# The head of the q, k, v stage with silu and folded biases made as rows, and the last unit's stores issued behind the barrier

## The chip, the cores and the metric

The kernel runs on one core of one Trainium2 chip. The metric is the device time of one launch in microseconds (us). The kernel before took 1349.85 us in the median of three runs (1345.46 to 1350.63).

## The reference

It is one transformer block with adaptive layer norm: x is 2 x 2048 x 256, c is 2 x 256. Cut to what matters here:

```python
mod = (silu(c) @ wmod).reshape(2, 6, 1, 256)
sa, ca, ga, sb, cb, gb = (mod[:, i] for i in range(6))
ga, gb = sign-preserving max(|g|, 0.25)
h = layernorm(x) * (1 + ca) + sa
q, k, v = split(h @ w_attn + b_attn)          # 16 heads of 16, causal softmax, then w_proj, b_proj
x = x + ga * attention(h)
h = layernorm(x) * (1 + cb) + sb
x = x + gb * ffn(h)                            # three products with blockwise fp4 rounding
```

The first stage of the kernel does not form h with its scale and shift. It folds 1 + ca into the rows of w_attn, one copy for each of the two batches, and adds a folded bias sa @ w_attn + b_attn to the product. For q both are also multiplied by 1/4.

## The kernel before, in words

Three stages follow each other, each a block of five instruction streams with a barrier at its end: front_phase (layer norm, q, k, v), attention_phase, ffn_phase. PE is TensorE, DVE VectorE, ACT ScalarE, POOL GpSimd; SP only issues DMAs.

**Head of the front stage.** wm is the first 512 columns of wmod, wa is w_attn, xg (in the buffer spare) holds x. ACT's queue loads c transposed, channel on the partition, in two DMAs of single elements (lines 379 and 381); ACT makes exp(-c), DVE makes silu into sc (345 to 347). PE multiplies sc with wm (line 420), which gives the columns of sa and ca. DVE copies them and normalises the first unit of x (314), PE transposes it (turn_h, line 430), DVE folds ca into wab (321, 322). Then PE makes the folded biases: columns for q and k, eight matmuls with 2 columns each (439), and for v a row spread over all 128 partitions, for each batch two matmuls of 256 columns (446) and one that adds the bias row (448). DVE finishes them into bqk and bv (359 to 362) and counts bias_ok. Before bias_ok, DVE doesn't take the moments of unit 1, and ACT takes no product.

**Units.** A unit n is 512 rows of x; there are 8, four for each batch. In each unit PE makes four q and k products of 512 columns (line 460), before the last of them it turns the next unit's normalised x (430), then eight v products (469). ACT, DVE and POOL split q and k into three bf16 parts (404, 331, 408, 290), DVE adds bv (340). SP stores them: two DMAs of q parts and two of k parts (239), each when POOL has made its third part, and one of v (242), when DVE has added both halves. Behind unit 4 SP waits until batch 0 is stored and issues the loads of quad 0 (four heads) for the first 512 positions (semaphore qk_in0); behind units 5 and 6 it issues 12 loads for positions 512 to 2047 (qk_in1, line 485). Each engine then goes to the barrier; SP gets there when it has issued everything of unit 7.

**Ramp.** The attention stage begins with a ramp: 69 row-maximum units, PE making scores (766, 771) in a ring of seven PSUM banks and DVE reducing them (842). The first 11 units belong to query block 0, the next wait for qk_in1. After a query block DVE has five small instructions and, some units later, copies the negated maxima (neg_rows, 859), which SP writes to DRAM (711) and reads back (713); the copy of block 1 waits until the write of block 0 has landed. Ahead of its event number 30 PE needs the rest of wmod (wm in spare, loaded at line 684). SP's stream in the ramp is v_stage (657), wm (684), then the writes and reads of neg_rows in the order of the events. Behind the ramp the scores of quad 0 begin (795).

## Time and profile before

| | before |
|---|---|
| median of three runs | 1349.85 us |
| lowest, highest | 1345.46, 1350.63 us |
| the profiled execution's own time | 1346.6 us |
| its span in the profile | 1344.9 us |
| PE busy | 1263.0 us, 94% |
| DVE busy | 1134.6 us, 84% |
| ACT busy | 730.6 us, 54% |
| POOL busy | 300.3 us, 22% |

The span runs from the first to the last instruction; the execution's own time is 1.7 us longer. Shares are means over three stages: the front stage is the first 124 us, the ramp lasts until about 168 us. All times below are microseconds from the span's start. In a timeline row the first number is the start, the second the length of the group (from its first start to its last end), x is the number of instructions. A float32 matmul of the code is two instructions in the trace, a transpose is one.

### The profile page before, as it was taken

Reading aid. Unit: us, or ns where it says so; the run is one execution under the profiler, and the core shown is the slowest. Engines: PE = TensorE matmul, PEld = TensorE weight load, DVE = VectorE, ACT = ScalarE, POOL = GpSimd, SP = SyncE. Lnnn points to the kernel's source line nnn. Section 1 sums busy time; section 2 is a strip of 40 time slices with the busy share of each in tenths; the row PEclk is TensorE's granted clock in tenths of the full one; section 3 lists DMA queues with packets and bytes.
Section 4 is the critical chain, followed back from the end, with each engine's and each line's share of the span. In section 5 each row is a group of like instructions: output and inputs, shape, how many; then the busy total and the mean of one; then the engine's idle time right before and its main releaser. Section 6 shows DMA issues by size and latency. Waiting matters only on the chain. (4 is left out here: it accounts for less than half of the span.)

```text
span 1344.9 us, 43649 instructions
## 1 busy us (share of the span) xinstructions
PE 1263.0 (94%) x18856; PEld 760.5 (57%) x18856; DVE 1134.6 (84%) x2185; ACT 730.6 (54%) x995; POOL 300.3 (22%) x358
## 2 busy tenths in 40 slices
PE   7997799999999999999999999987877999999998
PEld 4654256655655655655556655643344666667665
DVE  3775999999999999999999999998608888888884
ACT  1552066766766766766766766754842333333332
POOL 1553010010010010010010010023432433333332
PEclk9998899999999999999999999997968999999999
DMA  3689131132132131131141131000011111111100
GB/s 94 204 239 247 49 78 32 23 82 53 24 82 53 24 81 53 24 81 32 23 81 32 23 81 32 8 11 5 7 33 32 36 46 36 35 47 35 39 24 20
DMA packets 90501, 75.27 MB, mean 56 GB/s; under 512 B 42200, under 2 KB 83162, under 8 KB 90330
## 3 DMA queue, kind: packets, MB, share of 16 engines
q1 hardware_dynamic: 86618, 69.57, 20.3%
q10 hardware_dynamic: 3712, 3.15, 0.9%
q8 instruction: 141, 2.31, 0.8%
q14 instruction: 30, 0.25, 0.1%
HBM read 47.13 MB, written 25.56 MB: 54 GB/s over the span
## 5 line engine op out<-in xcount | busy, mean ns | idle before, releaser
L842 DVE TENSOR_REDUCE part_max<-banks 128x1 f32<-128x512 f32 (+3 forms) x1120 | 700.2, 672 | 52.6 <-PE banks L771 28.0
L946 ACT ACTIVATE probs<-banks 128x1024 f32<-128x1024 f32 (+3 forms) x640 | 543.0, 898 | 269.2 <-PE banks L795 268.5
L766 PE MATMUL banks<-k_in,q_in 96*32 96x512 bf16 (+3 forms) x5120 | 446.0, 355 | 35.2 <-DVE part_max L842 27.6
L795 PE MATMUL banks<-q_in,k_in 99*32 99x512 bf16 (+3 forms) x5120 | 349.3, 350 | 3.9 <-ACT probs L946 2.5
L741 PE MATMUL banks<-probs,v_in 128*32 128x256 f32 (+2 forms) x4608 | 338.7, 370 | 3.3 <-POOL probs L998 2.6
L766 PEld LDWEIGHTS banks<-k_in,q_in 96*32 96x32 bf16 x5120 | 145.7, 96 | 162.2 <-DVE part_max L842 71.3
L998 POOL TENSOR_SCALAR_AFFINE_SELECT probs<-probs 128x512 f32<-128x512 f32 x128 | 81.5, 637 | 685.2 <-ACT probs L946 685.0
L795 PEld LDWEIGHTS banks<-q_in,k_in 99*32 99x32 bf16 x5120 | 130.3, 97 | 100.4 <-ACT probs L946 15.5
L741 PEld LDWEIGHTS banks<-probs,v_in 128*32 128x32 f32 x4608 | 134.0, 111 | 87.1 <-POOL probs L998 8.0
L771 PE MATMUL banks<-mask_q,identb 128*32 128x128 bf16 x2048 | 109.1, 224 | 0.0
L1386 PE MATMUL banks<-wdT_g,h2T 128*128 128x256 f32 (+1 forms) x384 | 94.8, 389 | 4.3 <-ACT h2T L1312 4.3
L1341 PE MATMUL banks<-wgT,hqT 128*128 128x352 f32 x256 | 83.6, 470 | 0.0
L1341 PE MATMUL banks<-wuT,hqT 128*128 128x352 f32 x256 | 81.0, 459 | 0.0
L1386 PEld LDWEIGHTS banks<-wdT_g,h2T 128*128 128x128 f32 (+1 forms) x384 | 67.7, 189 | 22.7 <-issue 16.1
L1196 POOL TENSOR_TENSOR act_in<-xk_q,sc_q 128x704 f32<-128x704 f32 x32 | 44.4, 1388 | 133.0 <-DVE xk_q L1259 133.0
L771 PEld LDWEIGHTS banks<-mask_q,identb 128*32 128x32 bf16 x2048 | 61.0, 99 | 22.4
L1341 PEld LDWEIGHTS banks<-wuT,hqT 128*128 128x128 f32 x256 | 48.8, 191 | 27.3 <-issue 0.2
L1341 PEld LDWEIGHTS banks<-wgT,hqT 128*128 128x128 f32 x256 | 47.3, 195 | 22.2 <-issue 2.5
L460 PE MATMUL banks<-hT,wab 128*128 128x512 f32 x128 | 59.6, 611 | 0.1
L1290 ACT ACTIVATE yT<-banks 128x256 f32<-128x256 f32 x32 | 12.3, 384 | 79.1 <-PE banks L1396 79.1
L1183 POOL TENSOR_TENSOR xn_q<-act_in,inv_q 128x704 f32<-128x704 f32 x32 | 44.4, 1387 | 47.6 <-DVE inv_q L1274 47.6
L1301 ACT ACTIVATE gate<-banks 128x704 f32<-128x704 f32 x32 | 24.3, 758 | 35.7 <-PE banks L1341 35.7
(134 smaller groups left out, 1118.1 us busy)
## 6 DMA issues: line engine op xcount, KB each, us to landing
q_in<-q_parts SPq DMA_DIRECT2D x48, 192.0 KB, 3.7
k_in<-k_parts SPq DMA_DIRECT2D x48, 192.0 KB, 3.8
q_parts<-spare SPq DMA_DIRECT2D x16, 384.0 KB, 5.4
k_parts<-spare SPq DMA_DIRECT2D x16, 384.0 KB, 6.0
v_rows<-spare SPq DMA_DIRECT2D x8, 512.0 KB, 6.8
v_stage<-v_rows SPq DMA_DIRECT2D x8, 512.0 KB, 4.3
y_rows<-ys SPq DMA_DIRECT2D x32, 128.0 KB, 2.1
yt<-y_rows SPq DMA_DIRECT2D x32, 128.0 KB, 2.1
```

Of the source, the lines that this page charges most:

```text
L460: mm = pe.matmul(banks[:, 2 + m, :], wab[:, b, k, m * P:(m + 1) * P], hT[:, u, k, :], start=(k == 0), stop=(k == CT - 1))
L741: mm = pe.matmul(o_ps[32 * h:32 * h + 32, lo:hi], v[:, kt, h, :], probs[:, s % 2, h, lo:hi], start=(kt == 0 and half == 0), stop=(kt == (q ...
L766: mm = pe.matmul(banks[c:c + STRIP, bank, at:at + keys], q_in[0:KR, first + i, q0 + c:q0 + c + STRIP], k_in[0:KR, first + i, j * GT:j * GT ...
L771: mm = pe.matmul(banks[c:c + STRIP, bank, at + keys - P:at + keys], identb[:, c:c + STRIP], kept["mask_q"][:], start=False, stop=True, til ...
L795: mm = pe.matmul(sT[c:c + STRIP, h, lo:GT], k_in[:, buf * QUAD + h, kt * P + c:kt * P + c + STRIP], q_in[:, buf * QUAD + h, qb * GT + lo:( ...
L842: dve.reduce_max(part_max[:, qb % 2, h0:h0 + nh, t, j:j + 1], banks[:, bank, 0:nh * keys].rearrange("p (h k) -> p h k", h=nh), AX.X).then_ ...
L946: act.activation(probs[:, s % 2, 2 * p:2 * p + 2, lo:GT], sT[:, 2 * p:2 * p + 2, lo:GT], ACT.Exp)\
L998: pool.affine_select(out=diagonal, in_=diagonal, compare_op=ALU.is_ge, fill=0.0, base=0, pattern=[[0, QUAD], [1, P]], channel_multiplier=- ...
L1183: pool.tensor_tensor(blocks(xn2[:, b, :]), blocks(act_in[:, b, 0:I]), spread(inv2[:, b, :], NB2), ALU.mult).then_inc(q2["normed"], 1)
L1196: pool.tensor_tensor(blocks(act_in[:, b, 0:I]), blocks(xk2[:, b, :]), spread(sc2[:, b, :], NB2), ALU.mult).then_inc(q2["quantised"], 1)
L1341: mm = pe.matmul(banks[:, bank + a, 0:HI], hqT[:, b, k, :], wT[:, k, a * HI:(a + 1) * HI], start=(k == 0), stop=(k == CT - 1))
L1386: mm = pe.matmul(banks[:, 7, 0:C], h2T[0:w, k, :], wdT_g[0:w, b, k, :], start=(k == 0), stop=(k == NK - 1))
```

## The change: what it does

- c is loaded as it lies, 2 rows of 256, by one DMA. exp and silu are made on 2 partitions x 256; PE turns the result with two transposes, DVE copies it into sc.
- SP issues x of unit 0 ahead of wm. b_attn comes in one DMA, 2 rows of 768.
- The folded biases of q, k and v are made as rows: four matmuls with sa as the stationary operand and 384 columns of wa each, ahead of turn_h(0). DVE adds b_attn to both halves. PE turns the q and k part with four transposes and spreads the v part with one matmul of 256 columns for each batch, whose stationary operand is a column of the identity.
- SP issues no store of unit 7 in the front stage. The five stores are issued in the ramp, behind v_stage and wm and ahead of the first neg_rows.

```diff
+def unit_buffers(kept):
+
+    spare2 = kept["spare2"]
+    parts = spare2[:, 0:6 * 1024].bitcast(BF16).rearrange("p (u m t n) -> p u m t n", u=2, m=2 * CT, t=3)
+    vs = spare2[:, 6 * 1024:8 * 1024].rearrange("p (u t c) -> p u t c", u=2, t=GT // P)
+    return parts, vs
+
+
+def store_part(sp, kept, n, m, qs_dram, ks_dram):
+
+    b, i, u = n // NG, n % NG, n % 2
+    dram = qs_dram if m < CT else ks_dram
+    row = b * C + (m % CT) * P
+    sp.dma_start(dram[:, row:row + P, i * GT:(i + 1) * GT].rearrange("t p n -> p t n"),
+                 unit_buffers(kept)[0][:, u, m, :, :]).then_inc(kept["parts_out"][u], 16)
+
+
+def store_v(sp, kept, n, v_dram):
+
+    b, i, u = n // NG, n % NG, n % 2
+    sp.dma_start(v_dram[b, i * GT:(i + 1) * GT, :].rearrange("(t p) c -> p t c", p=P),
+                 unit_buffers(kept)[1][:, u, :, :]).then_inc(kept["v_out"][u], 16)
...
-        cc, ec = sb("cc", [P, CT, B]), sb("ec", [P, CT, B])
+        cc, ec = sb("cc", [B, C]), sb("ec", [B, C])
         wm = sb("wm", [P, CT, 2 * C])
         wa, wab = sb("wa", [P, CT, 3 * C]), sb("wab", [P, B, CT, 3 * C])
         sa, ca1 = sb("sa", [P, CT, B]), sb("ca1", [P, CT, B])
-        bqk_in, bqk, bv_row, bv = sb("bqk_in", [P, M]), sb("bqk", [P, M, B]), sb("bv_row", [1, C]), sb("bv", [P, B, C])
-        ones = sb("ones1", [1, P])
+        b_in, b_rows = sb("b_in", [B, 3 * C]), sb("b_rows", [B, 3 * C])
+        bqk, bv = sb("bqk", [P, M, B]), sb("bv", [P, B, C])
...
+            load_x(sp, 0)
             sp.dma_start(wm[:], wmod[:, 0:2 * C].rearrange("(t p) n -> p t n", p=P)).then_inc(wm_in, 16)
-            load_x(sp, 0)
             sp.dma_start(wa[:], w_attn.rearrange("(t p) n -> p t n", p=P)).then_inc(wa_in, 16)
-            sp.dma_start(bv_row[:], b_attn[2 * C:3 * C].rearrange("(a n) -> a n", a=1)).then_inc(bias_in, 16)
-            sp.dma_start(bqk_in[:], b_attn[0:2 * C].rearrange("(m p) -> p m", p=P),
-                         allow_slow_non_contiguous=True).then_inc(bias_in, 16)
+            sp.dma_start(b_in[:], b_attn.rearrange("(a n) -> a n", a=1).to_broadcast([B, 3 * C])).then_inc(bias_in, 16)
             load_x(sp, 1)
             sp.dma_start(kept["wproj"][:], w_proj.rearrange("(t p) n -> p t n", p=P)).then_inc(misc_in, 16)
             sp.dma_start(kept["brow"][:], b_proj.rearrange("(a n) -> a n", a=1)).then_inc(misc_in, 16)
             for n in range(N):
                 b, i, u = where(n)
-                for m in range(M):
-                    sp.wait_ge(third_ok, M * n + m + 1)
-                    dram = qs_dram if m < CT else ks_dram
-                    row = b * C + (m % CT) * P
-                    sp.dma_start(dram[:, row:row + P, i * GT:(i + 1) * GT].rearrange("t p n -> p t n"),
-                                 parts[:, u, m, :, :]).then_inc(parts_out[u], 16)
-                sp.wait_ge(v_ok, 2 * n + 2)
-                sp.dma_start(v_dram[b, i * GT:(i + 1) * GT, :].rearrange("(t p) c -> p t c", p=P), vs[:, u, :, :])\
-                  .then_inc(v_out[u], 16)
+                if n + 1 < N:
+                    for m in range(M):
+                        sp.wait_ge(third_ok, M * n + m + 1)
+                        store_part(sp, kept, n, m, qs_dram, ks_dram)
+                    sp.wait_ge(v_ok, 2 * n + 2)
+                    store_v(sp, kept, n, v_dram)
...
-            dve.tensor_tensor(sc[:], cc[:], ec[:], ALU.mult).then_inc(c_silu, 1)
+            dve.tensor_tensor(cc[:], cc[:], ec[:], ALU.mult).then_inc(c_silu, 1)
+            dve.wait_ge(c_turned, 1)
+            dve.tensor_copy(sc[:], banks[:, 6, 0:CT * B].rearrange("p (t b) -> p t b", b=B)).then_inc(c_ok, 1)
             take_moments(0)
...
-            dve.wait_ge(bias_in, 32)
-            dve.wait_ge(bias_mm, 2)
-            chain(dve.tensor_tensor(bqk[:], banks[:, 7, 0:M * B].rearrange("p (m b) -> p m b", b=B),
-                                    bqk_in[:].unsqueeze(2).to_broadcast([P, M, B]), ALU.add))
-            dve.tensor_scalar(bqk[:, 0:CT, :], bqk[:, 0:CT, :], SCALE, None, ALU.mult).then_inc(bias_ok, 1)
+            dve.wait_ge(bias_in, 16)
+            dve.wait_ge(rows_mm, 1)
+            for a in range(2):
+                ins = dve.tensor_tensor(b_rows[:, a * HC:(a + 1) * HC], banks[0:B, 6 + a, 0:HC],
+                                        b_in[:, a * HC:(a + 1) * HC], ALU.add)
+            ins.then_inc(rows_ok, 1)
+            dve.wait_ge(bias_mm, 1)
+            turned = banks[:, 7, 0:M * B].rearrange("p (m b) -> p m b", b=B)
+            dve.tensor_scalar(bqk[:, 0:CT, :], turned[:, 0:CT, :], SCALE, None, ALU.mult).then_inc(bias_ok, 1)
+            dve.tensor_copy(bqk[:, CT:M, :], turned[:, CT:M, :]).then_inc(bias_ok, 1)
             dve.tensor_copy(bv[:], banks[:, 6, :].rearrange("p (b c) -> p b c", b=B)).then_inc(bias_ok, 1)
-            dve.wait_ge(bias_ok, 2)
+            dve.wait_ge(bias_ok, 3)
...
-            act.dma_start(cc[:, 0, :], c[:, 0:P].rearrange("b p -> p b"), allow_slow_non_contiguous=True)\
-               .then_inc(c_in, 16)
-            act.dma_start(cc[:, 1, :], c[:, P:C].rearrange("b p -> p b"), allow_slow_non_contiguous=True)\
-               .then_inc(c_in, 16)
-            act.wait_ge(c_in, 32)
+            act.dma_start(cc[:], c[:, :]).then_inc(c_in, 16)
+            act.wait_ge(c_in, 16)
             act.activation(ec[:], cc[:], ACT.Exp, scale=-1.0).then_inc(c_exp, 1)
...
+            pe.wait_ge(idents, 3)
             pe.wait_ge(c_silu, 1)
+            for t in range(CT):
+                tr = pe.transpose(banks[:, 6, t * B:(t + 1) * B], cc[:, t * P:(t + 1) * P], identf[0:B, 0:B])
+            tr.then_inc(c_turned, 1)
+            pe.wait_ge(c_ok, 1)
             pe.wait_ge(wm_in, 16)
...
-            pe.wait_ge(idents, 3)
-            turn_h(0)
             pe.wait_ge(wa_in, 16)
             pe.wait_ge(cols_ok, 2)
+            for a in range(2):
+                for k in range(CT):
+                    mm = pe.matmul(banks[0:B, 6 + a, 0:HC], sa[:, k, :], wa[:, k, a * HC:(a + 1) * HC],
+                                   start=(k == 0), stop=(k == CT - 1))
+            mm.then_inc(rows_mm, 1)
+            turn_h(0)
+            pe.wait_ge(rows_ok, 1)
             for m in range(M):
-                for k in range(CT):
-                    mm = pe.matmul(banks[:, 7, m * B:(m + 1) * B], wa[:, k, m * P:(m + 1) * P], sa[:, k, :],
-                                   start=(k == 0), stop=(k == CT - 1))
-            mm.then_inc(bias_mm, 1)
-            pe.wait_ge(bias_in, 32)
-            pe.wait_ge(consts, 2)
+                tr = pe.transpose(banks[:, 7, m * B:(m + 1) * B], b_rows[:, m * P:(m + 1) * P], identf[0:B, 0:B])
             for b in range(B):
-                for k in range(CT):
-                    pe.matmul(banks[:, 6, b * C:(b + 1) * C], sa[:, k, b:b + 1].to_broadcast([P, P]),
-                              wa[:, k, 2 * C:3 * C], start=(k == 0), stop=False)
-                mm = pe.matmul(banks[:, 6, b * C:(b + 1) * C], ones[:], bv_row[:], start=False, stop=True)
+                mm = pe.matmul(banks[:, 6, b * C:(b + 1) * C], identf[0:B, b:b + 1].to_broadcast([B, P]),
+                               b_rows[:, 2 * C:3 * C], start=True, stop=True)
             mm.then_inc(bias_mm, 1)
...
                 sp.dma_start(wm, wmod[:, 2 * C:6 * C].rearrange("(t p) n -> p t n", p=P)).then_inc(wm_in, 16)
+                for m in range(2 * CT):
+                    store_part(sp, kept, B * NG - 1, m, qs_dram, ks_dram)
+                store_v(sp, kept, B * NG - 1, v_dram)
```

The SP stream before, from the last load of quad 0 in the front stage; the branches are the two sides of the barrier, q_parts, k_parts and v_rows are the stores of unit 7.

```order
L485 DMA k_in<-k_parts 16x4x1536
L239 DMA q_parts<-spare 128x3x512 x2
L239 DMA k_parts<-spare 128x3x512 x2
L242 DMA v_rows<-spare 128x4x256
L177 UNCONDITIONAL_BRANCH
L966 UNCONDITIONAL_BRANCH
L657 DMA v_stage<-v_rows 128x16x64
L684 DMA spare<-in_L_wmod 128x2x1024
L711 DMA neg_rows_dram<-neg_rows 48x128
```

The same place of the SP stream now.

```order
L510 DMA k_in<-k_parts 16x4x1536
L202 UNCONDITIONAL_BRANCH
L994 UNCONDITIONAL_BRANCH
L682 DMA v_stage<-v_rows 128x16x64
L709 DMA spare<-in_L_wmod 128x2x1024
L182 DMA q_parts<-spare 128x3x512 x2
L182 DMA k_parts<-spare 128x3x512 x2
L189 DMA v_rows<-spare 128x4x256
L739 DMA neg_rows_dram<-neg_rows 48x128
```

Five stores have moved from ahead of the barrier to behind the loads of v_stage and wm.

The PE stream before, from its first matmul to the first products of unit 0; here a row counts matmuls of the code.

```order
L420 MATMUL banks<-sc,wm 128x2 x8
L430 MATMUL banks<-identf,spare 128x128 x8
L439 MATMUL banks<-sa,wa 128x2 x8
L446 MATMUL banks<-wa,sa 128x256 x2
L448 MATMUL banks<-bv_row,ones 128x256
L446 MATMUL banks<-wa,sa 128x256 x2
L448 MATMUL banks<-bv_row,ones 128x256
L460 MATMUL banks<-hT,wab 128x512 x6
```

The same place of the PE stream now.

```order
L439 MATMUL banks<-identf,cc 128x2 x2
L447 MATMUL banks<-sc,wm 128x2 x8
L464 MATMUL banks<-wa,sa 2x384 x4
L457 MATMUL banks<-identf,spare 128x128 x8
L470 MATMUL banks<-identf,b_rows 128x2 x4
L472 MATMUL banks<-b_rows,identf 128x256 x2
L485 MATMUL banks<-hT,wab 128x512 x6
```

The product that makes the biases now stands ahead of turn_h(0); between turn_h(0) and unit 0 there are four transposes and two matmuls where there were eight short matmuls and six of 256 columns.

## Rows read from the trace of the kernel before

**Rows 1.** The page: busy time, share of the span and instructions of each engine.

```profile
PE 1263.0 (94%) x18856; PEld 760.5 (57%) x18856; DVE 1134.6 (84%) x2185; ACT 730.6 (54%) x995; POOL 300.3 (22%) x358
```

**Rows 2.** Timeline of the head: start, us, engine, line, operation [idle before <-releaser].

```profile
1.87 1.28 ACT L384 ACT_TABLE_LOAD   x1 [1.87 <-issue]
...
6.99 0.21 ACT L384 ACTIVATE ec<-cc 128x4 f32<-128x4 f32 x1 [3.84 <-DMA cc<-in_L_c]
...
7.43 0.18 DVE L346 RECIPROCAL ec<-ec 128x4 f32<-128x4 f32 x1
...
7.87 3.57 PE L420 MATMUL banks<-sc,wm 128*128 128x2 f32 x16 [7.87 <-DVE sc L347]
...
13.36 1.94 PE L430 MATMUL banks<-identf,spare 128*128 128x128 f32 x8 [1.92 <-DVE spare L314]
...
15.09 3.41 PE L439 MATMUL banks<-sa,wa 128*128 128x2 f32 x16
...
18.36 2.05 PE L446 MATMUL banks<-wa,sa 128*128 128x256 f32 x4
...
23.50 1.22 PE L448 MATMUL banks<-bv_row,ones 1*128 1x256 f32 x2
...
24.65 7.44 PE L460 MATMUL banks<-hT,wab 128*128 128x512 f32 x12
```

**Rows 3.** DMAs issued between 1.2 and 1.5: count, KB, us to landing.

```profile
spare<-in_L_attn_x SPq DMA_DIRECT2D x1, 512.0 KB, 5.8
```

**Rows 4.** Groups by line and shape: count | busy, mean ns | idle before.

```profile
L340 DVE TENSOR_TENSOR spare<-banks,bv 128x512 f32<-128x512 f32 x16 | 10.4, 684 | 2.3 <-PE banks L469 2.2
...
L1250 DVE RECIPROCAL inv_q<-sc_q 128x16 f32<-128x16 f32 x32 | 8.1, 253 | 1.1
...
L892 DVE RECIPROCAL spare<-spare 88x64 f32<-88x64 f32 x4 | 2.2, 549 | 0.1
```

**Rows 5.** Timeline of unit 0, weight loads of its products and turn_h(1).

```profile
27.37 0.34 PEld L460 LDWEIGHTS banks<-hT,wab 128*128 128x128 f32 x1 [0.52 <-issue]
...
28.23 0.34 PEld L460 LDWEIGHTS banks<-hT,wab 128*128 128x128 f32 x1 [0.52 <-issue]
...
29.21 2.09 DVE L314 TENSOR_SCALAR spare<-spare,mv,rstd 128x256 f32<-128x256 f32 x4 [1.56 <-POOL rstd L276]
...
31.92 1.04 PE L430 MATMUL banks<-identf,spare 128*128 128x128 f32 x8
```

**Rows 6.** Timeline of the front stage's end and the start of the ramp, PE, DVE, SP.

```profile
110.30 4.42 SPq L485 DMA_DIRECT2D q_in<-q_parts  x1
...
116.68 0.51 SPq L485 DMA_DIRECT2D k_in<-k_parts  x1
...
117.10 0.69 DVE L340 TENSOR_TENSOR spare<-banks,bv 128x512 f32<-128x512 f32 x1 [0.96 <-PE banks L469]
...
118.34 3.47 SPq L239 DMA_DIRECT2D k_parts<-spare  x2
...
122.24 1.56 SPq L242 DMA_DIRECT2D v_rows<-spare  x1
...
124.28 3.08 SPq L657 DMA_DIRECT2D v_stage<-v_rows  x1
...
127.42 5.73 SPq L684 DMA_DIRECT2D spare<-in_L_wmod  x1
```

**Rows 7.** DMAs issued between 116.5 and 117.5, and at 107.7 (v_rows): us to landing.

```profile
k_in<-k_parts SPq DMA_DIRECT2D x1, 192.0 KB, 10.8
...
q_parts<-spare SPq DMA_DIRECT2D x1, 384.0 KB, 9.4
...
v_rows<-spare SPq DMA_DIRECT2D x1, 512.0 KB, 14.2
```

**Rows 8.** Timeline of the ramp, DVE and PE.

```profile
125.41 6.22 DVE L842 TENSOR_REDUCE part_max<-banks 128x4 f32<-128x512 f32 x11 [7.62 <-PE banks L771]
...
132.60 3.08 DVE L842 TENSOR_REDUCE part_max<-banks 128x1 f32<-128x512 f32 x5
...
139.78 1.98 PE L782 MATMUL banks<-spare,sc 128*128 128x512 f32 x4
...
152.38 0.21 DVE L859 COPY neg_rows<-banks 48x128 bf16<-48x128 bf16 x1
```

More of the change, by code:

```diff
@@ L174, in front_phase @@
     N = B * NG
+    HC = 3 * C // 2
     SCALE = HD ** -0.5
@@ L195, in front_phase @@
         rest = sb("rest", [P, M, GT])
-        spare2 = kept["spare2"]
-        parts = spare2[:, 0:6 * 1024].bitcast(BF16).rearrange("p (u m t n) -> p u m t n", u=2, m=M, t=3)
-        vs = spare2[:, 6 * 1024:8 * 1024].rearrange("p (u t c) -> p u t c", u=2, t=TG)
+        parts, vs = unit_buffers(kept)
         c_in, wm_in, wa_in, bias_in, misc_in = (sem(n) for n in ("c_in", "wm_in", "wa_in", "bias_in", "misc_in"))
@@ L202, in front_phase @@
         zeroed, idents, consts = sem("zeroed"), sem("idents"), sem("consts")
-        c_exp, c_silu, cols_mm, cols_ok = sem("c_exp"), sem("c_silu"), sem("cols_mm"), sem("cols_ok")
-        bias_mm, bias_ok, wab_ok = sem("bias_mm"), sem("bias_ok"), sem("wab_ok")
+        c_exp, c_silu, c_turned, c_ok = sem("c_exp"), sem("c_silu"), sem("c_turned"), sem("c_ok")
+        cols_mm, cols_ok, wab_ok = sem("cols_mm"), sem("cols_ok"), sem("wab_ok")
+        rows_mm, rows_ok, bias_mm, bias_ok = sem("rows_mm"), sem("rows_ok"), sem("bias_mm"), sem("bias_ok")
         dve_own, pool_own = sem("dve_own"), sem("pool_own")
@@ L259, in _ @@
             pool.memset(kept["nhalf"][:], -0.5).then_inc(consts, 1)
-            pool.memset(ones[:], 1.0).then_inc(consts, 1)
             pool.wait_ge(zeroed, 3)
@@ L267, in _ @@
                                pattern=[[-1, P]], channel_multiplier=1).then_inc(idents, 1)
-            pool.wait_ge(consts, 2)
+            pool.wait_ge(consts, 1)
             def root(n):
@@ L279, in root @@
                 pool.memset(kept["k_in"][KR:KRM, n, :].bitcast(F32), TWO_ONES).then_inc(consts, 1)
-                pool.wait_ge(consts, 3 + n)
+                pool.wait_ge(consts, 2 + n)
             for n in range(2):
@@ L392, in _ @@
             turn_h(0)
-            act.wait_ge(bias_ok, 2)
+            act.wait_ge(bias_ok, 3)
             for n in range(N):
@@ L463, in _ @@
                 if n == 0:
-                    pe.wait_ge(bias_ok, 2)
+                    pe.wait_ge(bias_ok, 3)
                 need(pe, v_ok, 2 * n)
```

## The prediction

> **What bounds the kernel now.** I read the page first. PE is busy for 94% and DVE for 84% of the span [rows 1], but that is a mean over three stages; the change touches only the first 124 us and the ramp, and whatever is saved there moves everything behind it forward, since no later stage waits for anything but the stage ahead of it. So I read the timeline of three places.
>
> The head: PE stands still until 7.87, when sc is there. sc hangs on c, whose transposed load lets ACT begin exp only at 6.99, 3.84 after its table was loaded. Then PE works nearly without a gap: columns of sa and ca until 11.44, turn_h(0) 13.36 to 15.30, short bias matmuls to 18.5, v biases from 18.36 to 24.72, unit 0 from 24.65 [rows 2]. hT and wab are ready long before, so unit 0 waits for nothing but the bias work in front of it on PE.
>
> Unit 0: the weight loads at 27.37 and 28.23 are 0.86 apart, one float32 instruction of 512 columns each. turn_h(1) takes 1.04 for eight transposes, turn_h(0) took 1.94 for the same eight [rows 2, 5]. By these durations PE runs the head at half pace (its 1.2 GHz level) and goes to full pace (2.4 GHz) at about 28.5. turn_h(1) begins at 31.9, DVE's normalise ends at 31.3 [rows 5]; that DVE chain starts with the biases at 24.7. PE and the chain come together within 0.6, so what the biases gain both must gain.
>
> The end of the stage: DVE is done at 117.79 and SP's last load of quad 0 is issued at 117.19. Then SP issues five stores, the last until 123.80, and the ramp begins at 124.28 [rows 6]. For 6 us the issue of stores alone holds four engines. The ramp itself is bound by DVE, whose reductions follow without a gap from 125.41 [rows 8].
>
> **The change part by part: the head.**
> Load of c and silu. The load is now two rows in place of 512 single elements. The trace has no such load of c. From above it is bounded by its own 6.99; from below by the table load, which now starts about 0.5 earlier (one DMA issue fewer) and ends near 2.7. I take 3.3, since two long rows are no work for the DMA engines. Then: exp on 256 columns 0.4 (0.21 for 4, an estimate), add 0.4 and multiply 0.4 (512 columns from PSUM take 0.684), the reciprocal. That one is dear: 253 ns for 16 columns and 549 for 64 [rows 4] make 6.2 ns for each column more, 1.74 for 256, where it was 0.18 [rows 2]. Two transposes at 0.24 (1.94 / 8) and a copy of 0.2, and 0.25 for hand-overs: 3.3 + 0.4 + 0.4 + 1.74 + 0.4 + 0.5 + 0.2 + 0.25 = 7.2. wm now stands in the queue where x stood, issued at about 1.3 and landing 5.8 later [rows 3], at 7.1. So PE starts its columns at 7.2, 0.7 earlier. If c came at 6.99 it would start at 10.9, 3.0 later than before. x comes earlier and the moments of unit 0 start at 7.2, as before or sooner; POOL's root still ends before the columns do.
>
> The Trainium skill's page "VectorE: DVE Perf Modes", section "First, the fixed hardware budget", says that a reciprocal is an iterative divide with a repeat count of 8. With the 0.96 GHz that the skill's overview gives for VectorE that would be 8.3 ns a column, an estimate, and 2.1 for the instruction. The trace's 6.2 ns is less; by the page sc would come 0.4 later.
>
> Row biases. cols are ready at 7.2 + 3.57 + 0.2 = 11.0. Four matmuls are eight instructions of 384 columns, 0.64 each at half pace (0.86 x 384/512): 5.1, to 16.1. DVE's two additions of 384 columns, 0.54 each, lie beside turn_h(0), which is now behind them: 1.9, to 18.0. Four transposes 1.0; two v matmuls as L448's pairs, at most 1.22 each [rows 2], 2.3: biases at 21.3. Before they were there at 24.7: a gain of 3.4 with PE at half pace throughout. If the unbroken 384-column stream brings PE to full pace as unit 0's stream did after some 4 us, at about 15.2, it is: product to 15.6, additions to 16.8 (turn_h(0) takes 1.04 and hides), transposes 0.5, v 1.2, biases at 18.5: 6.2 gained. Between these ends I take 5.0: the stream is the densest work so far, but transposes and the pauses of the v matmuls follow and may lose the pace again. Unit 0 starts 5.0 earlier, and so do moments, root, normalise and turn_h(1), behind bias_ok as before. bias_in, 6 KB behind wa, is wanted only at 16. DVE's additions come after fold(0), done at 14.5 before and sooner now, so they wait for PE alone.
>
> **The change part by part: the stores.** Without them SP is through at 117.19 and DVE's 117.79 sets the barrier: 117.79 + 0.48 (123.80 to 124.28) = 118.3, which is 6.0 earlier. On this scale (the head's gain apart, which shifts loads and compute alike) DVE begins at 119.4 and has its 11 reductions and five small instructions of block 0 behind it at 126.6 (132.60 - 6.0) [rows 8]. The next unit needs qk_in1. Its last load was issued at 116.68 and landed 10.8 later, at 127.5 [rows 6, 7]. Before this was hidden by the stores; now it is late. PE then needs 0.6 for the unit (1.13 from the barrier to the first reduction, for twice the matmuls), DVE resumes at 128.1: gain 4.5. But the first store, issued at 117.24, landed at 126.6, ahead of that load [rows 7]: they shared the DMA engines. Without it the load may land at 126.5, and the gain is 5.5; v_stage, issued at 118.3, takes up part of the room. I take 5.0, with 3.5 and 6.0 as ends.
>
> The Trainium skill's page "DMA: Bandwidth & Descriptors", section "Queues, rings and completion order", says that completion isn't first in, first out for one issuing engine: a later DMA may finish first. The trace agrees in the pair just named. By that rule the five loads are not safe from v_stage and wm behind them, and the gain is 4.5 or less; by a strict order it would be 5.5.
>
> What the stores now delay: v_stage (wanted by POOL for values after 170) nothing. wm goes ahead of 2 MB, so it lands about 6 earlier, and PE wants it at 139.78 - 5. The first neg_rows write stands behind the stores, at about 134 to 138; the copy that waits for it is due at 147.4 (152.38 - 5), ten later. The stores of batch 1 are read much later.
>
> **Sum.** 5.0 + 5.0 = 10.0. The profiled execution took 1346.6: 1336.6. It lies below the median of the runs, 1349.85; the mean of the four executions known is 1348.1, so I put the time at 1338.
>
> **The rivals.**
> Both ends high: PE at full pace from 15 on and the loads in time, 6.2 + 6.0 = 12.2: 1336. For it: unit 0's own warm-up, the shared landing. Against: transposes and short matmuls in between.
> A weak head: PE stays at half pace or c lands late, near 5.5. The head gives 1.5 to 3.4, the sum 6.5 to 8.4, about 1341. For it: between 18.4 and 24.7 PE had dense work with pauses and stayed at half pace.
> The loads are the new bound: qk_in1 lands 3 later than before, as v_stage and wm crowd it; the stores give 1.5, in all 6.5: 1341.5. For it: the queue was so full that SP was held 4.42 for one load at 110.30 [rows 6]. Against: the same bytes stood behind it before.
> Slower: SP is clogged by the stores ahead of the first neg_rows write. v_stage and wm are issued until 118.3 + 3.1 + 5.7 = 127.1; at 4.42 for each of the five stores SP is through at 149.2, and if the write takes the 14.2 of the slowest v_rows [rows 7], it lands at 163.4, 16 after DVE wants to copy block 1. The time would be 1338 + 16 = 1354. DVE is touched from a landing at 147.4 on, the change is a loss from 157.4 on. Against: k_parts twice and v_rows took 5.0 of issue together in a full queue.
> That the stores' move does nothing is excluded: no other engine works between 117.8 and 124.3.
>
> **Chances.** The forecast 0.50, both ends high 0.13, a weak head 0.20, loads the bound 0.10, slower 0.03, and 0.04 for nothing gained for a cause that I don't see. The forecast's own range is 1335 to 1341. With the rivals and the 5 us by which runs of the kernel before differ, 8 in 10 lie between 1332 and 1344. 0.5% of the time is 6.7, about what a measurement here can tell from no change. The forecast's 10 and the high case are beyond it, the two weak cases half of the time: 0.82 faster, 0.15 same, 0.03 slower.
>
> **What would show it.** Right: exp before 4, PE's first column matmuls near 7.2, unit 0 near 19.7, turn_h(1) near 27; DVE's last addition of the front stage and the ramp's first matmul 0.5 apart; in the ramp one DVE idle of about 1.5 ahead of reduction 12, released by PE which waited for the loads; no wait at the copies of neg_rows. Wrong: c landing after 5, unit 0 starting after 22, a DVE gap over 3 at reduction 12, or PE waiting for wm.

## The result, and the profile after

| | before | after |
|---|---|---|
| median, 6 runs each, same chip | 1349.13 us | 1338.02 us |
| lowest, highest | 1345.46, 1350.63 | 1336.99, 1339.01 |
| the profiled execution's own time | 1346.6 | 1337.74 |
| its span | 1344.9 | 1336.0 |

The ratio is 0.9921, with a 95% interval from 0.9906 to 0.9936: the changed kernel is faster, by 11.1 us between the medians (the interval gives 8.6 to 12.7). The forecast was 1338. Its terms agree less well than their sum. Lines of the kernel have other numbers now: what was L384 is L406, L346 L364, L430 L457, L460 L485, L469 L494, L485 (the loads) L510, L782 L810, L842 L870.

The page after, busy time of each engine as in [rows 1]:

```profile
PE 1255.4 (94%) x18846; PEld 751.0 (56%) x18846; DVE 1136.1 (85%) x2188; ACT 729.7 (55%) x995; POOL 299.7 (22%) x357
```

As before, the shares over the whole span don't show what changed; the places do. The head of the changed kernel, all engines, answers to [rows 2, 5]; columns as there:

```profile
1.40 1.28 ACT L406 ACT_TABLE_LOAD   x1 [1.40 <-PEq L1449]
...
2.69 0.41 ACT L406 ACTIVATE ec<-cc 2x256 f32<-2x256 f32 x1
...
3.46 1.74 DVE L364 RECIPROCAL ec<-ec 2x256 f32<-2x256 f32 x1
...
6.38 3.58 PE L447 MATMUL banks<-sc,wm 128*128 128x2 f32 x16 [0.26 <-DVE sc L367]
...
10.38 5.28 PE L464 MATMUL banks<-wa,sa 128*2 128x384 f32 x8 [0.41 <-DVE ca L372]
...
15.59 1.34 PE L457 MATMUL banks<-identf,spare 128*128 128x128 f32 x8
...
16.86 0.41 PE L470 MATMUL banks<-identf,b_rows 2*128 2x2 f32 x4
...
17.13 1.10 PE L472 MATMUL banks<-b_rows,identf 2*128 2x256 f32 x4
18.17 5.42 PE L485 MATMUL banks<-hT,wab 128*128 128x512 f32 x12
...
24.66 1.09 PE L457 MATMUL banks<-identf,spare 128*128 128x128 f32 x8 [1.08 <-DVE spare L332]
```

ACT no longer waits for c: exp follows the table load at once. The product of the rows takes 5.28, half pace, and PE comes to full pace in turn_h(0), which takes 1.34 for what took 1.94; unit 0's twelve products take 5.42 for what took 7.44. Unit 0 begins 6.5 earlier than before, turn_h(1) 7.3 earlier. Unit 2 then gives part of it back, PE:

```profile
49.19 1.07 PE L457 MATMUL banks<-identf,spare 128*128 128x128 f32 x8 [1.92 <-issue]
50.10 3.43 PE L485 MATMUL banks<-hT,wab 128*128 128x512 f32 x4
```

The same stretch in windows: the length, busy time and number of instructions of PE, weight loads, DVE, ACT and POOL in each microsecond, then the granted clock, the DMAs' share and their rate in GB/s:

```profile
49.00:50.00 1.00, 0.81 (x8) 0.84 (x9) 1.00 (x4) 0.00 (x0) 0.00 (x0) 1.00 1.10 343
...
51.00:52.00 1.00, 1.00 (x2) 0.44 (x2) 1.00 (x2) 0.50 (x1) 0.92 (x2) 0.50 1.08 346
52.00:53.00 1.00, 1.00 (x2) 0.34 (x1) 0.39 (x2) 1.00 (x3) 0.94 (x2) 0.50 0.43 151
```

PE stood still for 1.92 ahead of turn_h(3), until DVE's normalise(3) ended at 49.10, and the four instructions of L485 behind it took 3.43, where the same line takes 1.88 elsewhere; the granted clock went to 0.50, the lower of the two levels. In the kernel before this wait was 0.72 and the clock stayed at 1.00. The end of the stage and the ramp, SP, DVE and PE, answer to [rows 6, 8]:

```profile
111.45 0.49 SPq L510 DMA_DIRECT2D k_in<-k_parts  x1
...
112.27 0.69 DVE L358 TENSOR_TENSOR spare<-banks,bv 128x512 f32<-128x512 f32 x1 [0.96 <-PE banks L494]
...
113.67 9.86 SPq L709 DMA_DIRECT2D spare<-in_L_wmod  x1
...
113.98 6.13 DVE L870 TENSOR_REDUCE part_max<-banks 128x4 f32<-128x512 f32 x11 [1.02 <-PE banks L799]
...
124.08 2.00 PE L794 MATMUL banks<-k_in,q_in 96*32 96x512 bf16 x20 [7.23 <-DMA k_in<-k_parts]
...
124.74 3.08 DVE L870 TENSOR_REDUCE part_max<-banks 128x1 f32<-128x512 f32 x5 [3.57 <-PE banks L794]
...
142.25 3.63 PE L810 MATMUL banks<-spare,sc 128*128 128x512 f32 x4
```

Its last load of quad 0, us to landing, as in [rows 7]:

```profile
k_in<-k_parts SPq DMA_DIRECT2D x1, 192.0 KB, 12.5
```

DVE's last addition ends at 112.96, 4.83 earlier than 117.79. The ramp starts 11 earlier (113.25, was 124.28). But the load issued at 111.45 lands at 123.95, PE waits for it for 7.23, and DVE for PE for 3.57. Reduction 12 comes at 124.74, 7.86 earlier than 132.60. A row of the rest of mod then ran at half pace (3.63 for 1.98 in [rows 8]) and DVE lost another 0.9. The first exp of the scores, at 169.26 before, comes at 162.44: 6.8 of the span's 8.9 are there, the rest appears in the quads, where nothing was changed.

### The profile page after: what moved, and what is told of

It is laid out like the page before. It is cut to its first block and busy times, and to the rows that moved or that the text cites. A ratio compares the mean times of both kernels' runs of the same rounds, so it can differ in the third digit from the quotient of the medians.

```text
span 1336.0 us, 43628 instructions
## 1 busy us (share of the span) xinstructions
PE 1255.4 (94%) x18846; PEld 751.0 (56%) x18846; DVE 1136.1 (85%) x2188; ACT 729.7 (55%) x995; POOL 299.7 (22%) x357
## 5 line engine op out<-in xcount | busy, mean ns | idle before, releaser
L870 DVE TENSOR_REDUCE part_max<-banks 128x1 f32<-128x512 f32 (+3 forms) x1120 | 699.9, 671 | 48.8 <-PE banks L799 21.3
L1414 PE MATMUL banks<-wdT_g,h2T 128*128 128x256 f32 (+1 forms) x384 | 94.8, 389 | 4.3 <-ACT h2T L1340 4.3
L485 PE MATMUL banks<-hT,wab 128*128 128x512 f32 x128 | 59.1, 606 | 0.0
L1335 ACT ACTIVATE big_q<-xn_q 128x256 f32<-128x256 f32 x32 | 13.3, 417 | 56.2 <-DVE xn_q L1279 56.2
```

The costliest lines, as they stand in the source:

```text
L485: mm = pe.matmul(banks[:, 2 + m, :], wab[:, b, k, m * P:(m + 1) * P], hT[:, u, k, :], start=(k == 0), stop=(k == CT - 1))
L870: dve.reduce_max(part_max[:, qb % 2, h0:h0 + nh, t, j:j + 1], banks[:, bank, 0:nh * keys].rearrange("p (h k) -> p h k", h=nh), AX.X).then_ ...
L1414: mm = pe.matmul(banks[:, 7, 0:C], h2T[0:w, k, :], wdT_g[0:w, b, k, :], start=(k == 0), stop=(k == NK - 1))
```

## The experiments

Each row gives the median, its ratio to the kernel before on the same chip with the 95% interval, where there is one, and from the profile the end of DVE's last addition, the landing of the last load of quad 0 (with the stores only: the end of PE's wait for it) and the start of reduction 12.

| kernel | median, us | ratio | DVE done | load landed | reduction 12 |
|---|---|---|---|---|---|
| before | 1349.13 | 1 | 117.79 | 127.5 | 132.60 |
| changed | 1338.02 | 0.9921 (0.9906 to 0.9936) | 112.96 | 123.95 | 124.74 |
| changed, again | 1337.93 | 0.9917 (0.9888 to 0.9946) | 111.38 | 124.4 | 125.17 |
| head only | 1341.16 | 0.9935 (0.9919 to 0.9951) | 110.91 | 122.2 | 127.52 |
| stores only | 1343.75 | 0.9961 (0.9947 to 0.9975) | 117.81 | 129.1 | 129.79 |
| v_stage last | 1338.58 | 0.9914 (0.9896 to 0.9932) | 113.25 | 126.8 | 127.61 |
| split fold | 1338.99 | 0.9919 (0.9898 to 0.9940) | 111.54 | 125.0 | 125.86 |
| early loads | 1333.55 | 0.9903 (0.9886 to 0.9921) | 111.48 | 117.4 | 120.41 |
| early loads, split fold | 1333.24 | 0.9892 (0.9874 to 0.9911) | 112.00 | 116.1 | 120.12 |
| early loads, again | 1333.24 | 0.9885 (0.9862 to 0.9908) | 110.73 | 120.3 | 121.06 |
| c in columns, one run | 1339.12 | | 114.61 | 125.3 | 126.12 |
| rows behind turn_h(0), one run | 1339.63 | | 113.00 | 125.4 | 126.23 |

The kernel before had a median of 1348.39 (head only to split fold), 1346.64 (early loads, with and without split fold, and the two kernels run once) and 1349.20 (the two repetitions) on the three chips of the experiments. The medians are otherwise of six runs, of nine for stores only, five for early loads and four for early loads with split fold; the places are from one profile each.

**One part alone.** The head without the moved stores, against the changed kernel:

```diff
-                if n + 1 < N:
+                if True:
...
-                for m in range(2 * CT):
-                    store_part(sp, kept, B * NG - 1, m, qs_dram, ks_dram)
-                store_v(sp, kept, B * NG - 1, v_dram)
```

> The changed kernel with the five stores of unit 7 issued in the front stage again; only the head is new. Theory (parts are separate, and the head's gain is 4.8 us by the time that DVE ends the front stage, the rest of its 6.5 being lost again in unit 2): DVE's last addition ends near 113.0, the barrier falls near 119.4, and the kernel is 4.5 to 5 us shorter than the one before. Rival A (the head's gain is eaten later, so that the whole change is the stores): within 1 us of the kernel before. Rival B (half of the 11 us are the head alone, at its full 6.5): 6.5 us shorter. The PE wait ahead of turn_h(3) should be 1.9 us again and PE's granted clock 0.5 from about 50.3 on.

And the moved stores alone, against the kernel before:

```diff
-                for m in range(M):
-                    sp.wait_ge(third_ok, M * n + m + 1)
...
+                if n + 1 < N:
+                    for m in range(M):
+                        sp.wait_ge(third_ok, M * n + m + 1)
+                        store_part(sp, kept, n, m, qs_dram, ks_dram)
...
+                for m in range(2 * CT):
+                    store_part(sp, kept, B * NG - 1, m, qs_dram, ks_dram)
+                store_v(sp, kept, B * NG - 1, v_dram)
```

> The kernel before with only the five stores moved behind the barrier, v_stage and wm. Theory: barrier near 118.3 (6.0 earlier), the last load of qk_in1 lands near 128.8 (1.3 later than in the kernel before, since v_stage and wm share the DMA engines with it), DVE restarts near 129.6 after an idle of 3 to 3.6 us; the kernel is 3 to 4 us shorter. Rival A (the load lands as before or sooner, gain 4.5 to 5.5). Rival B (stores are worth nothing, since the load was the real bound): 0 to 1 us.

Measured: the head alone is 7.2 us below the kernel before (4.5 to 5 expected, 6.5 by rival B), the stores alone 4.6 (3 to 4 expected). The sum, 11.9, is the change's 11.1 within the intervals. DVE in the kernel with the head alone:

```profile
120.34 6.22 DVE L867 TENSOR_REDUCE part_max<-banks 128x4 f32<-128x512 f32 x11 [9.43 <-PE banks L796]
...
127.52 3.07 DVE L867 TENSOR_REDUCE part_max<-banks 128x1 f32<-128x512 f32 x5
```

DVE and PE in the kernel with the moved stores alone:

```profile
129.12 2.00 PE L790 MATMUL banks<-k_in,q_in 96*32 96x512 bf16 x20 [7.06 <-DMA k_in<-k_parts]
...
129.79 3.08 DVE L866 TENSOR_REDUCE part_max<-banks 128x1 f32<-128x512 f32 x5 [3.40 <-PE banks L790]
```

With the stores ahead of the barrier DVE stands still for 9.4, reduction 12 follows without a gap and is 5.1 earlier. With them behind it reduction 12 waits 3.4 for the load and is 2.8 earlier. 5.1 + 2.8 is the 7.9 of the change. The gap comes with the stores' move, not with the head. With the head alone DVE is done 6.9 earlier, not 4.8: unit 0 began at 17.25, and though PE again stood still for 1.82 in unit 2, the clock did not fall as it had been expected to.

**Is v_stage what delays the load?** In the changed kernel it is issued 1.8 behind the last load and ahead of wm. Here it goes to the end of SP's queue:

```diff
                 store_v(sp, kept, B * NG - 1, v_dram)
+                load_v(sp, 0)
...
-            load_v(sp, 0)
```

> The changed kernel with v_stage issued behind wm and the stores of unit 7 in place of ahead of wm. Theory (v_stage's short rows, moved at 125 to 150 GB/s between 118 and 124, delay the last load of qk_in1): the load lands 1.3 to 2.5 us earlier than 123.95, near 122, DVE's idle ahead of reduction 12 falls from 3.6 to 1.5 to 2, and the kernel is 1 to 2 us shorter than the changed one, if wm is not late instead. Rival A (the load lands when the queue of unit 6's stores and loads is through, whatever stands behind it): landing within 0.5 us of 123.95, no difference. Rival B (wm takes v_stage's place in the crowd): the load as late, wm landing earlier than 129.5.

SP and DVE in this kernel:

```profile
102.96 4.19 SPq L189 DMA_DIRECT2D v_rows<-spare  x1
...
107.19 5.02 SPq L510 DMA_DIRECT2D q_in<-q_parts  x1
...
127.61 3.08 DVE L871 TENSOR_REDUCE part_max<-banks 128x1 f32<-128x512 f32 x5 [4.20 <-PE banks L795]
```

The last load, issued at 114.14, takes 12.7 and the gap is 4.20, no smaller; by the time too there is no difference, 1338.58 against 1338.02. v_stage is not the cause. wm and the stores took its place in the queue, though, as rival B had it, so it is shown only that this transfer in particular doesn't matter, not that none behind the load does. SP was held for 4.19 and 5.02 on the v store of unit 6 and the load behind it, longer than in the changed kernel (2.36 and 3.68), so that here SP and not DVE, done at 113.25, set the barrier: the queue was behind already before the last load was issued.

**Does the wait in unit 2 cost the head its gain?** DVE folds ca into the second batch's weights between unit 1 and normalise(3), 3.2 us in one piece. Here half of it goes to unit 2:

```diff
-                if n == 1:
-                    fold(1)
+                if n in (1, 2):
+                    fold(1, range(n - 1, n))
```

> The changed kernel with fold(1), the four DVE instructions that make the weights of batch 1 in unit 1, split: one half in unit 1, one half in unit 2. Theory (in the changed kernel DVE reaches normalise(3) 1.9 us after PE wants turn_h(3), and that idle of PE brings its granted clock to 0.5 for three to four us, which costs another 1.7): the wait ahead of turn_h(3) is under 0.5 us, the products of unit 2 behind it take 1.88 and not 3.43, the front stage ends 2.5 to 3 us earlier, and the kernel is 2 to 3 us shorter than the changed one. Rival A (the wait moves to turn_h(4), as unit 2 has no more room than unit 1): no gain at the stage's end. Rival B (the wait goes but the clock falls anyway): about 1.2 us.

PE and DVE in this kernel:

```profile
46.92 1.07 PE L458 MATMUL banks<-identf,spare 128*128 128x128 f32 x8 [0.36 <-issue]
...
125.19 2.00 PE L795 MATMUL banks<-k_in,q_in 96*32 96x512 bf16 x20 [9.69 <-DMA k_in<-k_parts]
...
125.86 3.08 DVE L871 TENSOR_REDUCE part_max<-banks 128x1 f32<-128x512 f32 x5 [6.03 <-PE banks L795]
```

The wait fell from 1.92 to 0.36, no product of unit 2 ran at half pace, and DVE was done 1.4 earlier. None of it arrived: the last load, issued at 110.94, took 14.1, and the gap grew to 6.03. The median is 1338.99, where 2 to 3 us less than the changed kernel's were expected. What is saved in the stage ahead of a late load is waited for behind it.

Nor was the 1.4 the split's. From the start of unit 0 to DVE's last addition it took 93.1 in the kernel before, 93.6 to 94.0 in the five executions with the whole fold, the wait of about 1.9 and no fall of the clock, 94.1 with the split (93.9 with early loads as well), and 94.8 to 95.1 in the three in which the clock fell. So the wait costs under 1 us and the fall about 1 more, and the split wins back neither. It brought turn_h(3) 1.7 ahead of the same place in the changed kernel's repetition (46.92 against 48.58), but by turn_h(6) the two were level (82.32 and 82.33).

**The loads ahead of unit 6's stores.** All 12 loads of qk_in1 are issued behind unit 5's stores; the stores of units 6 and 7 both go behind the barrier:

```diff
-                if n + 1 < N:
+                if n + 2 < N:
...
-                if NG < n < NG + 3:
-                    load_pieces(sp, kept, qs_dram, ks_dram, 0, 0, 1, PIECES[6 * (n - NG - 1):6 * (n - NG)])
+                if n == NG + 1:
+                    load_pieces(sp, kept, qs_dram, ks_dram, 0, 0, 1, PIECES)
...
+                for late in (B * NG - 2, B * NG - 1):
+                    for m in range(2 * CT):
+                        store_part(sp, kept, late, m, qs_dram, ks_dram)
+                    store_v(sp, kept, late, v_dram)
```

> The changed kernel with all 12 loads of qk_in1 issued behind unit 5's stores, and the stores of unit 6 behind the barrier too, ahead of unit 7's. Theory (behind the barrier the kernel waits only for the last load, and that lands late because unit 6's stores are in the DMA queue ahead of it, at 125 to 150 GB/s; in the changed kernel it was issued at 111.4 and landed at 124): the last load is issued near 101 and lands before 115, DVE goes from reduction 11 to 12 with no idle but the five small instructions, the ramp is 3.5 us further on at reduction 12, and the kernel is 3 to 4.5 us shorter than the changed one. Rival A (4 MB of stores behind the barrier now delay wm, or the first write of neg_rows beyond 141, where the copy of block 1 wants it): the gain is less than 2 and a DVE idle of over 1 us stands elsewhere in the ramp. Rival B (the executions' own scatter hides it): traces as in the theory, no difference in the times.

SP and DVE in this kernel:

```profile
100.55 0.43 SPq L510 DMA_DIRECT2D k_in<-k_parts  x1
...
120.41 3.08 DVE L871 TENSOR_REDUCE part_max<-banks 128x1 f32<-128x512 f32 x5
...
131.66 5.34 DVE L871 TENSOR_REDUCE part_max<-banks 128x1 f32<-128x384 f32 x9 [0.68 <-PE banks L800]
```

The last load is issued at 100.55, 10.9 earlier, and lands at 117.4, 6.6 earlier. The gap is gone, reduction 12 is 4.3 earlier than in the changed kernel and the first exp 4.6 (157.84). The stores of two units stand in SP's queue now, the write of neg_rows is issued at 127.88, and the copy of block 1 doesn't wait for it; up to there DVE's only wait is the 0.68, for PE.

What is slow in the queue is not what the expectation names. The DMAs in windows, first of the changed kernel, where 108 to 112 moves mostly unit 6's stores and 118 to 124 the last loads beside v_stage and wm:

```profile
108.00:112.00 4.00, 4.00 (x18) 3.04 (x16) 2.01 (x3) 2.14 (x4) 3.06 (x3) 1.00 1.12 341
...
118.00:124.00 6.00, 0.00 (x0) 0.00 (x0) 3.00 (x9) 0.00 (x0) 0.00 (x0) 0.55 1.17 138
```

then with early loads, where up to v_stage's issue at 111.78 the loads have the queue to themselves:

```profile
104.00:108.00 4.00, 4.00 (x12) 2.09 (x11) 1.50 (x2) 2.98 (x6) 2.25 (x2) 1.00 1.03 144
108.00:112.00 4.00, 2.95 (x27) 2.31 (x28) 2.13 (x3) 1.18 (x3) 2.57 (x4) 1.00 1.05 156
```

The stores go at 341 GB/s, the loads at about 150 even alone: the twelve land one behind the other, about 1.3 apart. So with unit 6's stores out of the way it is the twelve loads themselves that take until 117.4. With the split fold as well:

> The edits of the early loads and of the split fold together. Theory (the split fold ended the front stage 1.4 us earlier, 111.5 against 113.0, and got nothing for it since the last load of qk_in1 was the bound, landing at 125.0; with that load out of the way it counts): 1 to 2 us shorter than the early loads alone. Rival (the split only moves PE's waits to later units): the same time as the early loads alone.

1333.24 against 1333.55, where 1 to 2 us had been expected: the split gives nothing here either. DVE was done at 112.0, not earlier than without it, and in both kernels of that pair unit 2 kept its full pace.

**What in the head gave how much.** Two kernels, run once each, in 1339.12 and 1339.63. First c and silu in columns as before, on the changed kernel:

```diff
-            act.dma_start(cc[:], c[:, :]).then_inc(c_in, 16)
-            act.wait_ge(c_in, 16)
+            act.dma_start(cc[:, 0, :], c[:, 0:P].rearrange("b p -> p b"), allow_slow_non_contiguous=True)\
+               .then_inc(c_in, 16)
+            act.dma_start(cc[:, 1, :], c[:, P:C].rearrange("b p -> p b"), allow_slow_non_contiguous=True)\
+               .then_inc(c_in, 16)
+            act.wait_ge(c_in, 32)
...
-            for t in range(CT):
-                tr = pe.transpose(banks[:, 6, t * B:(t + 1) * B], cc[:, t * P:(t + 1) * P], identf[0:B, 0:B])
```

> The changed kernel with c loaded transposed by two DMAs of single elements and silu made on columns, as before; biases as rows, and x ahead of wm, as changed. Theory (of the head's 6.5 us at the biases, the load of c and silu bring about 1.5 and the rows the rest): exp at 6.5 to 7, the column matmuls start at 7.4 to 7.9 in place of 6.4, unit 0 at 19.2 to 19.7 in place of 18.2. Rival (wm, now behind x, is what PE waits for): the start is within 0.3 of 6.4 to 6.7 even so, and c's load is worth nothing.

```profile
7.05 0.20 ACT L407 ACTIVATE ec<-cc 128x4 f32<-128x4 f32 x1 [3.87 <-DMA cc<-in_L_c]
...
11.93 5.28 PE L461 MATMUL banks<-wa,sa 128*2 128x384 f32 x8 [0.41 <-DVE ca L370]
...
19.69 5.42 PE L482 MATMUL banks<-hT,wab 128*128 128x512 f32 x12
```

Then the rows' product behind turn_h(0) in place of ahead of it:

```diff
+            turn_h(0)
             for a in range(2):
...
-            turn_h(0)
```

> The changed kernel with the row product (four matmuls of 384 columns) behind turn_h(0) in place of ahead of it. Theory (the 5.3 us product stands beside DVE's normalise when it is ahead; behind, PE is idle from 10.0 to 11.9 and turn_h(0) runs at half pace): turn_h(0) starts near 11.9 and takes 1.9, the product runs 13.7 to 18.8, then 1.1 for DVE's additions which nothing hides, unit 0 starts at 21 to 21.5 in place of 18.2. Rival A (PE reaches full pace at the same moment as in the changed kernel, about 15): the product takes under 4, unit 0 starts before 20. Rival B (order is indifferent, only the lesser work counts): within 0.5 of 18.2.

```profile
11.77 1.97 PE L457 MATMUL banks<-identf,spare 128*128 128x128 f32 x8 [1.81 <-DVE spare L332]
13.67 3.21 PE L465 MATMUL banks<-wa,sa 128*2 128x384 f32 x8
...
19.36 5.42 PE L485 MATMUL banks<-hT,wab 128*128 128x512 f32 x12
```

Unit 0 begins at 24.65 before, 19.69 with c in columns, 18.17 as changed: the rows of biases (with x ahead of wm) are worth 5.0, c in rows 1.5, as expected. With the order turned it begins at 19.36, not at 21 or later: rival A was right, the product takes only 3.21 when it stands later, because PE comes to full pace in the midst of it. But that doesn't pay for the 1.81 that PE waits for normalise(0).

The order is worth 1.2 against this one execution, and the comparison has scatter in it: in the eight executions with the whole changed head the product starts at 10.4 each time and takes 5.28 in three and 4.08 to 4.91 in five, as PE comes to full pace sooner or later, and unit 0 begins between 16.93 and 18.17. All of them are earlier than 19.36.

**Changed and early loads once more, on one chip.**

> The changed kernel once more, beside the early loads on the same chip. Theory (the early loads take 4.3 us of DVE's idle away): 1337 to 1340 if the kernel before is at 1347 to 1349, and 3.5 to 5 us above the early loads; DVE's idle ahead of reduction 12 is again 3 to 6 us, and the landing of the last load of qk_in1 scatters by 1 to 2 us against the first trace. Rival (that idle was the accident of one execution): an idle under 1.5 us here and less than 2 us between the two.

> The early loads once more, beside the changed kernel on the same chip. Theory: 1332 to 1335, with no idle of DVE ahead of reduction 12. Rival (the gain over the changed kernel came from another chip or hour): within 2 us of the changed kernel in this call.

1337.93 (1333.63 to 1342.97) and 1333.24 (1332.20 to 1335.73), six runs each: 4.7 apart in the median, where the first runs, on different chips, were 4.5 apart. Only the medians are well apart: the single runs overlap, and so do the intervals of the two ratios, so that the gain is shown less surely than its size suggests. PE and DVE, first of the changed kernel:

```profile
124.50 2.00 PE L794 MATMUL banks<-k_in,q_in 96*32 96x512 bf16 x20 [4.48 <-DMA k_in<-k_parts]
...
125.17 3.08 DVE L870 TENSOR_REDUCE part_max<-banks 128x1 f32<-128x512 f32 x5 [2.91 <-PE banks L794]
```

then of the kernel with early loads:

```profile
120.39 2.00 PE L795 MATMUL banks<-k_in,q_in 96*32 96x512 bf16 x20 [5.77 <-DMA k_in<-k_parts]
...
121.06 3.08 DVE L871 TENSOR_REDUCE part_max<-banks 128x1 f32<-128x512 f32 x5 [2.12 <-PE banks L795]
```

In this execution the early load took 20.5 from issue to landing, 120.3, and DVE waited 2.12: early issue does not remove the gap in every execution. In this execution of the changed kernel SP was held 5.84 and 3.95 ahead of the last loads and was through with the last of them at 113.41, 2.0 behind DVE's last addition: SP set the barrier.

## Why the prediction was right, and where its terms were off

The mechanism was right in both parts, and each part alone is faster. Two terms were mis-sized, in opposite directions, and that the median came out at 1338.02 is luck as far as the last microseconds go: the gain taken was 10.0, and at reduction 12 the profile has 7.9.

**The load of c and silu: right.** c was there before the table load ended, against 3.3 taken. The reciprocal took 1.74, as worked out from two shapes. Columns began at 6.38, against 7.2: c, the addition, the transposes and the hand-overs were each a little shorter. From the repeat count of 8 that the Trainium skill's page "VectorE: DVE Perf Modes", section "First, the fixed hardware budget", states, the prediction had worked out an estimate of 2.1 for the reciprocal; the run measures 1.74, and the measurement decides.

**The row biases: the high end was true.** The product took 5.28 at half pace (5.1 taken). But what stands behind it ran at full pace, which the prediction had put at one end only: four transposes and the v matmuls took 1.3 where half pace would have made it 3.3. Unit 0 at 18.17 is 6.5 earlier (6.5 to 7.7 in the eight executions with this head), the term was 5.0. The prediction's high end had PE at full pace from about 15.2 on; the runs show that the moment differs from execution to execution.

**PE and the DVE chain gain the same: failed at unit 2.** The prediction looked at turn_h(1) and stopped there. In unit 1 PE's products came 7.2 earlier, DVE's last piece before fold(1) only 6.0 (42.71 for 48.73), and PE waited 1.92 ahead of turn_h(3) in place of 0.72. That is 1.2 lost there; in the profiled execution the granted clock fell as well, which made four products last 1.55 longer, so that turn_h(4) kept only 4.3 of its lead. So the head's net is 4.8 in this execution, the size of the term, by two errors that cancel, and 6.3 to 7.1 in the four executions in which the clock stayed up (DVE done at 111.5, 111.4, 110.9 and 110.7) and unit 0 also began 0.4 to 1.2 sooner.

**The stores: 5.0 taken, 3.0 measured.** The barrier came as predicted: 0.3 from DVE's end to the ramp's first matmul, against 0.5. The step that failed is the landing of qk_in1, and with it the premise that the head's gain "shifts loads and compute alike". The prediction kept the landing at 127.5, or 126.5 without the store in its way, which on the scale shifted by the head's 4.8 is 122.7 or 121.7; it landed at 123.95. In the repetition DVE was done 6.4 earlier than before, the load landed only 3.1 earlier, and reduction 12 came 7.4 earlier, which leaves 1.0 for the stores. So 4.8 and 3.0 are not two fixed sizes: once the load is late its landing sets reduction 12, whatever the head has gained. Of the sign "a DVE gap over 3 at reduction 12" the trace showed 3.57, so the rival with the loads as the new bound holds in its mechanism, at half its size: 1.3 later, not 3. The stores in front of the barrier had hidden it: with the head alone the load landed at 122.2, 5.3 before reduction 12 began, and reduction 12 had no gap. One cause is how much stands in the queue before it, unit 6's stores among them: moved ahead of these the load lands 6.6 earlier. What stands behind it seems to count too, as the rival had it, though no run isolates it: the last four loads land within 5.0 and 5.6 where stores follow them (before, head only), and within 6.5 to 7.8 in the six executions where wm follows, with v_stage or without it. The Trainium skill's page "DMA: Bandwidth & Descriptors", section "Queues, rings and completion order", says that a later DMA may finish first. The trace agrees in another pair: unit 6's v_rows, issued at 102.67, landed at 117.3, the load issued behind it at 105.07 landed at 116.0. But v_stage landed at 125.5, behind the last load: no run showed v_stage overtaking it, and taking it away changed nothing.

**The slower rival** had wm and the stores clog SP up to 149; SP was held 9.86 by the load of wm, yet all were issued by 128.74, and the copy of block 1, at 144.54, waited for nothing.

**The sum.** 4.8 + 3.0 at reduction 12, minus 1.0 for the row at half pace, is the 6.8 at the first exp; the repeated profile has 7.0. The medians differ by 11.1 and 11.3. Of the difference 2.5 is that the profiled execution of before lay below its median, of which the prediction allowed for 1.5. The remaining 2 came in the quads, where the code is the same, and only in the first pair of profiles (0.6 in the repetition). Whether the earlier start helps there in most executions, or both profiles of the changed kernel were unlucky ones, stays open.

The version that beats both by its medians is the one with early loads: 1333.2 to 1333.6, 13 to 16 below the kernel before on the same chips, and 4.7 below the changed kernel.

## What to carry to other kernels

When a stage's end comes forward, ask for each transfer that the next stage needs first what else the queue holds at its issue, since the time that a queue needs does not shrink with the compute in front of it; put what is read soon ahead of what is only stored, and count time from issue to landing, not from the barrier. A gain in the head of a pipeline has to be followed through each chain that meets further on, until all engines have moved by the same amount. And time that is saved ahead of a late transfer is worth nothing until the transfer is moved.

## What the runs showed of the hardware that was not expected

- **The granted clock after a short stop is not regular.** PE stood still for 1.8 to 2.1 ahead of turn_h(3) in eight executions. In three (1.92 in the changed kernel, 2.13 with v_stage last, 2.06 with c in columns) the clock fell to 0.50 and four products took 3.43, 2.99 and 3.53 for 1.88; in five (1.82, 1.86, 1.88, 1.91, 2.09) it stayed at 1.00. From unit 0 to the end of the stage it took 94.8 to 95.1 in the former, 93.6 to 94.0 in the latter.
- **The moment of full pace in the head isn't regular either.** The same product, started at the same 10.4, took 4.08 to 5.28, and unit 0 began between 16.93 and 18.17.
- **The record of the clock has a gap in the head.** From 10 to 14 it shows 1.00 in the changed kernel while the instructions of the product follow each other at 0.64, twice their time at full pace. There the pace has to be read from durations.
- **A load's landing hangs on the queue more than on its issue.** The last load of quad 0, 192 KB, took between 9.9 and 20.5 us to land. The loads alone in the queue moved at 144 to 156 GB/s, the stores at 341. Issue moved forward by 10.9 and landing by 6.6 in one pair of profiles, by 13.2 and 4.1 in the other.
- **A reciprocal costs by the column**, whatever the partitions: 1.74 for 2 x 256, 0.18 for 128 x 4, for the same number of elements.
